# Rows of the gated state from transposing transfers of its fp16 halves

**Trace summary.** One profiled execution on the slowest core, in us unless ns is written; L12 is line 12 of the kernel. 1 busy time (PEld: TensorE's weight loads), 2 busy tenths in 40 slices (PEclk: granted clock), 3 DMA queues, 4 the chain that ended last, 5 costly groups with the idle time before them and its releaser, 6 DMA issues.

```text
span 1460.3 us, 35488 instructions
## 1 busy us (share of the span) xinstructions
PE 1363.2 (93%) x14113; PEld 1149.6 (79%) x14113; DVE 1125.6 (77%) x2635; ACT 1101.9 (75%) x2613; POOL 679.2 (47%) x1042
## 2 busy tenths in 40 slices
PE   3999999999989999999979999999989999999985
PEld 3679877898778886888868987789867898688863
DVE  4576789787887778787887877978788777878774
ACT  3766788877877778777877867887788777878763
POOL 0454355544465435553455534554436543555332
PEclk9889999999999999999999999999999999999996
DMA  5330022300233003210142102130032300321000
GB/s 164 62 70 9 1 52 48 70 2 15 41 66 63 1 9 66 59 38 1 34 70 53 23 1 59 41 69 10 9 52 62 63 9 9 59 53 30 1 8 22
DMA packets 162166, 57.56 MB, mean 39 GB/s; under 512 B 142160, under 2 KB 160848, under 8 KB 162000
## 3 DMA queue, kind: packets, MB, share of 16 engines
q1 hardware_dynamic: 162000, 55.29, 18.0%
HBM read 13.31 MB, written 8.39 MB: 15 GB/s over the span
## 4 chain that ended last, share of the span: by engine, by line
PE 76%; DVE 9%; ACT 6%; DMA 4%; SPq 2%; POOL 2%; issue 1%; ACTq 0%; DVEq 0%; POOLq 0%
PE ps L650 30%; PE ps L658 15%; PE ps L624 5%; PE ps L641 4%; PE ps L725 3%; PE ps L809 3%; PE ps L845 3%; DMA fT_lo<-p_more 2%; PE ps L741 2%; PE ps L762 2%; ACT gates L1036 2%; PE ps L713 1%; PE ps L892 1%; PE ps L933 1%; DVE neg_max L1282 1%
## 5 line engine op out<-in xcount | busy, mean ns | idle before, releaser
L650 PE MATMUL ps<-aT_hi,wt_hi 128*128 128x256 f16 x1152 | 267.1, 273 | 0.0
L650 PE MATMUL ps<-aT_hi,wt_lo 128*128 128x256 f16 x1152 | 266.9, 273 | 0.0
L584 POOL TENSOR_TENSOR rh_lo<-state,rh_hi 128x512 f16<-128x512 f32 x96 | 111.8, 1164 | 193.4 <-ACT rh_hi L1067 193.1
L658 PE MATMUL ps<-aT_lo,wt_hi 128*128 128x256 f16 x1152 | 172.6, 273 | 0.0
L1036 ACT ACTIVATE gates<-ps,neg_max 128x128 f32<-128x128 f32 x512 | 146.2, 379 | 13.6 <-DVE neg_max L1282 12.8
L556 POOL TENSOR_TENSOR state<-gates,state 128x512 f16<-128x512 f32 x64 | 76.1, 1190 | 109.5 <-ACT state L1041 109.4
L1247 DVE BATCH_NORM_STATS2 stats<-resid 128x6 f32<-128x256 f32 x320 | 120.5, 419 | 5.5
L650 PEld LDWEIGHTS ps<-aT_hi,wt_hi 128*128 128x128 f16 x1152 | 112.6, 98 | 14.3
L579 POOL TENSOR_TENSOR fT_lo<-state,fT_hi 128x512 f16<-128x512 f32 x64 | 75.6, 1181 | 102.6 <-ACT fT_hi L1086 102.6
L650 PEld LDWEIGHTS ps<-aT_hi,wt_lo 128*128 128x128 f16 x1152 | 112.7, 98 | 12.8
L658 PEld LDWEIGHTS ps<-aT_lo,wt_hi 128*128 128x128 f16 x1152 | 111.7, 98 | 13.8 <-DVE aT_lo L1323 0.2
(11 more groups left out here) (226 smaller groups left out, 4466.4 us busy)
## 6 DMA issues: line engine op xcount, KB each, us to landing
x_in<-in_x_dram SPq DMA_DIRECT2D x32, 256.0 KB, 3.0
out_dram<-gates SPq DMA_DIRECT2D x32, 256.0 KB, 2.3
gates<-in_L_gnn_w_w_dram SPq DMA_DIRECT2D x3, 512.0 KB, 4.5
state<-in_L_gnn_u_w_dram SPq DMA_DIRECT2D x2, 256.0 KB, 6.2
aT_hi<-state SPq DMA_TRANSPOSE x32, 2.4
aT_lo<-state SPq DMA_TRANSPOSE x32, 2.5
rh_hi<-state SPq DMA_TRANSPOSE x32, 2.5
rh_lo<-state SPq DMA_TRANSPOSE x32, 2.5
```

The source lines that it names most:

```text
L584: nc.gpsimd.tensor_tensor(rh_lo[g][:, :, :], rh[g], rh_hi[g][:, :, :], ALU.subtract) \
L650: nc.tensor.matmul(chunked(bank(g, b))[:, c, :], w(k, c), f_hi[:, k, :], start=start and c == 0 and k == 0 and n == 0, stop=False, skip_gr ...
L658: last = nc.tensor.matmul(chunked(bank(g, b))[:, c, :], w_hi(k, c), f_lo[:, k, :], start=False, stop=stop and k == KC - 1, skip_group_chec ...
```

**Old kernel.**

| | before |
|---|---|
| median of 3 runs | 1464.36 us |
| the profiled execution, its own time | 1462.06 us |
| its span in the profile | 1460.3 us |
| granted TensorE clock, mean | 0.972 |
| TensorE busy | 1363.2 us (93%) |
| VectorE busy | 1125.6 us (77%) |
| ScalarE busy | 1101.9 us (75%) |
| GpSimd busy | 679.2 us (47%) |
| transposing transfers | 256 |

**Task.**

```python
h = x
for _ in range(T):                                  # T = 3
    a_in = jnp.einsum('nm,bmd->bnd', in_mat, h)     # in_mat and out_mat are adj
    a_out = jnp.einsum('nm,bmd->bnd', out_mat, h)
    av = jnp.concatenate([a_in, a_out], axis=-1)
    z = jax.nn.sigmoid(_lin(av, w3_w, w3_b) + _lin(h, u3_w, u3_b))
    r = jax.nn.sigmoid(_lin(av, w4_w, w4_b) + _lin(h, u3_w, u3_b))
    hv = jnp.tanh(_lin(av, w5_w, w5_b) + _lin(r * h, u5_w, u5_b))
    h = (1.0 - z) * h + z * hv
```

**Patch.** In the first two of the three gated steps, TensorE no longer transposes the state, ScalarE no longer copies the transposed state out of PSUM to `h16_hi`, and VectorE no longer subtracts to get `h16_lo`. SyncE instead issues two transposing transfers, one from `fT_hi` as soon as ScalarE has written it and one from `fT_lo` as soon as GpSimd has written it; both halves are also inputs of the state's own products. `neighbours` waits for both transfers. In the last step the transposes on TensorE stay, since the whole fp32 value is needed there. The rows in `h16_hi` and `h16_lo` lie in another order (column half, graph, column), also where the first step writes them, and the digits of `TURNS` are new for all five engines. The core of the diff, without these digits:

```diff
...
-    + STEPS * [("a_ps", 1), ("r_ps", 1), ("z_ps", 1), ("hv_ps", 1), ("hn_ps", 1)]
+    + STEPS * [("a_ps", 1), ("r_ps", 1), ("z_ps", 1), ("hv_ps", 1)] + [("hn_ps", 1)]
...
-                                         ("hs_hid", int(t < STEPS - 1)), ("h16_hid", int(t < STEPS - 1)))]
+                                         ("hs_hid", int(t < STEPS - 1)))]
...
-    + [e for t in range(STEPS) for e in (("a_lod", 1), ("rh_done", 1), ("kept_done", 1), ("h_step", 2),
-                                         ("h16_lod", int(t < STEPS - 1)))]
+    + [e for t in range(STEPS) for e in (("a_lod", 1), ("rh_done", 1), ("kept_done", 1), ("h_step", 2))]
...
-        h16_hi = [as_rows(t) for t in q_hi]
-        h16_lo = [as_rows(t) for t in q_lo]
+        h16_hi, h16_lo = ([flat(t).rearrange("p (c i d) -> p c i d", c=KC, i=GR) for t in part] for part in (q_hi, q_lo))
+
+        def blocks_of(t):
+            return t.rearrange("p i (c d) -> p c i d", c=KC)
+
+        def turned(t):
+            return t.rearrange("p c i d -> p (c i) d")
...
+        turns = Rises(ctx, nc, "turns", ["rows_turned"] * (32 * (STEPS - 1)))
+        rows_turned = turns.kind("rows_turned")
...
+            def state_rows(g, trip, t):
+
+                if t < STEPS - 1:
+                    sp.wait_ge(hs_hid[g], hs_hid.at(g, trip, t + 1))
+                    sp.dma_start_transpose(turned(h16_hi[g]), flat(fT_hi[g])).then_inc(rows_turned[g], 16)
+                    yield
+                    sp.wait_ge(hs_lod[g], hs_lod.at(g, trip, t + 1))
+                    sp.dma_start_transpose(turned(h16_lo[g]), flat(fT_lo[g])).then_inc(rows_turned[g], 16)
...
-            program(TURNS["SP"], {"scores": scores, "load_next": load_next, "norm3": norm3})
+            program(TURNS["SP"], {"scores": scores, "state_rows": state_rows, "load_next": load_next, "norm3": norm3})
...
             def state_transpose(g, trip, _n):
 
                 pool.wait_ge(h16_split[g], h16_split.at(g, trip, 1))
-                nc.gpsimd.tensor_tensor(h16_lo[g], feat[g][:, :, :], h16_hi[g], ALU.subtract).then_inc(first_lod[g], 1)
+                nc.gpsimd.tensor_tensor(h16_lo[g], blocks_of(feat[g][:, :, :]), h16_hi[g], ALU.subtract) \
+                    .then_inc(first_lod[g], 1)
...
@@ -802,12 +817,12 @@
                     pe.wait_ge(first_lod[g], first_lod.at(g, trip, 1))
                     pe.wait_ge(hT_done[g], hT_done.at(g, trip, 1))
                 else:
-                    pe.wait_ge(h16_lod[g], h16_lod.at(g, trip, t))
+                    pe.wait_ge(rows_turned[g], rows_turned.at(g, trip, 32 * t))
                 for c in range(KC):
                     for i in range(GR):
                         for n, a in enumerate((h16_hi, h16_lo)):
                             last = nc.tensor.matmul(chunked(bank(g, 1))[:, c, i * N:(i + 1) * N],
-                                                    a[g][:, i, c * P:(c + 1) * P], adjT16[:, :],
+                                                    a[g][:, c, i, :], adjT16[:, :],
                                                     start=(n == 0), stop=(n == 1))
                 last.then_inc(a_ps[g], 1)
...
             def state_rows(g, trip, t):
 
-                pe.wait_ge(h_step[g], h_step.at(g, trip, 2 * t + 2))
-                for i in range(GR):
-                    for c in range(KC):
-                        last = nc.tensor.transpose(bank(g, 1)[:, i * D + c * P:i * D + (c + 1) * P],
-                                                   hT[g][:, c, i * N:(i + 1) * N], ident[:, :])
-                last.then_inc(hn_ps[g], 1)
+                if t == STEPS - 1:
+                    pe.wait_ge(h_step[g], h_step.at(g, trip, 2 * t + 2))
+                    for i in range(GR):
+                        for c in range(KC):
+                            last = nc.tensor.transpose(bank(g, 1)[:, i * D + c * P:i * D + (c + 1) * P],
+                                                       hT[g][:, c, i * N:(i + 1) * N], ident[:, :])
+                    last.then_inc(hn_ps[g], 1)
...
-                nc.scalar.activation(h16_hi[g], feat[g][:, :, :], ACT.Copy).then_inc(h16_split[g], 1)
+                nc.scalar.activation(h16_hi[g], blocks_of(feat[g][:, :, :]), ACT.Copy).then_inc(h16_split[g], 1)
...
-            def state_rows(g, trip, t):
-                if t < STEPS - 1:
-                    act.wait_ge(hn_ps[g], hn_ps.at(g, trip, t + 1))
-                    nc.scalar.activation(flat(h16_hi[g]), bank(g, 1), ACT.Copy).then_inc(h16_hid[g], 1)
-
...
             def state_rows(g, trip, t):
-                if t < STEPS - 1:
-                    dve.wait_ge(h16_hid[g], h16_hid.at(g, trip, t + 1))
-                    v.tensor_tensor(flat(h16_lo[g]), bank(g, 1), flat(h16_hi[g]), ALU.subtract) \
-                        .then_inc(h16_lod[g], 1)
-                else:
-                    dve.wait_ge(hn_ps[g], hn_ps.at(g, trip, STEPS))
+                if t == STEPS - 1:
+                    dve.wait_ge(hn_ps[g], hn_ps.at(g, trip, 1))
                     v.scalar_tensor_tensor(whole(resid[g]), bank(g, 1), 1.0 / 2 ** STEPS, whole(feat[g]), ALU.mult,
                                            ALU.add).then_inc(resid_done[g], 1)
                     dve.wait_ge(resid_done[g], resid_done.at(g, trip, 1))

...
```

More of the change, by code:

```diff
@@ L43 @@
     "PE":
[L44 to L63, removed]
@@ L64 @@
-    "DVE":
[L65 to L77, removed]
@@ L78 @@
-    "ACT":
[L79 to L94, removed]
@@ L95 @@
-    "POOL":
[L96 to L102, removed]
@@ L103 @@
-    "SP":
[L104 to L107, removed]
+        "03120010110201132200131202301303200201001331111122002002200003202201300311111330113010001100223311002112"
+        "21101010201001000203131220132211112001100221230222120200323121333011010330302120031221030003232103022021"
@@ new lines @@
+        "01311321010231210302112311000203110033232231133201010220302302003100010121211330222300200320023010102211"
+        "30331111223010000323201130021232213031212101330313100313102231320212002221330121111303022131230302013032"
+        "32212100200121001223300313311223330201222321001233022311003102103303121321331221132300110202230031330120"
+        "30331122300331112021021320100203232032032203021121031331102102030102102033110022233121303221133110303110"
+        "03301122331202002122313201111230301223113002332010322320221100211000122233003131133232020123200231120332"
@@ new lines @@
+        "32010130121300311322331132211320031130200223001310233031133220010332211032121010003223203203220131020213"
+        "11330112021300002123301100231321230231122101301330130313012233202200112231130221113030122112030332013032"
+        "32202101200112002122330033131120203321323020211233203200113120130303322132111323113320011020220003131320"
+        "30133122300332110210312200110200323202332023110221310330112021030110203230112003312213023211211300313300"
+        "31310122331202001222131302231311001221210330321030233212201002021100122330031331133232202012322010123302"
@@ new lines @@
+        "02110033121033031122313231213120301312002020301331203033112230033122011023121010023223003203202301122131"
+        "01331021020310021200331102012233123032112131003313010331012233202002211321310122331100122113330203201032"
+        "23221010200211002312300321331123332010232022201133022013100312103303312121312321132030311200202300133123"
+        "03302112300133122101023210100303222023032203101022131313012102031100202330110102232321303112321100133130"
+        "03301122331202020213123102111203301222113003320130323220121002102100212330031321312303202133022202113302"
@@ new lines @@
+        "20130130121030333122131123211233100102032320001313230103123320031132021102321010030032222303221310002213"
+        "11330111202301000022331102033211023231122103103313100331021132320210022312131221130103112200233103323301"
+        "21212001202231322331311322332322231321222131312313333123233223211323322333333223222233333222333333333333",
+    "DVE":
+        "01003120110012120201322133033022003110123102102020320131010131030011320101012001221012021021300020312130"
+        "01310230121001302003210120123010120113320110211202320122311203302301012012302102320230022331332230101201"
+        "32030123123013230133011303020031320132012130132023012003210012011201310203211032320120133031210121312313"
+        "12220212130132001330213201230221322030223331320021032130120320311320133201330130300210313023120123210310"
+        "23021030120012011013102200312132302103213012311032112311222021133203102303210312012302210322302323031320"
+        "23101203103202113231032303130101303020331210230121031320230210301200120101132101023021323210201330123110"
+        "23112321212302112033102303012132010232120322303223313022301023101021302312301332031301033002033012113021"
+        "21230130230120032100121010231101023203123302102130123101231123213122021213030132030123120120321203223022"
```

(38 more changed lines are left out.)

**Forecast.** TensorE, busy for 93% of the span, was taken as the bound. From 1464 us, 27 us of its issue time went and 7 us of waits for new transfers came: 1444 us, range 1426 to 1467.

**Outcome.** Faster: a run takes 1.7% less time than it did.

The changed kernel takes 1441.18 us (median of four runs, 1436.46 to 1442.1) against 1464.72 us: a ratio of 0.983, 95% interval 0.9805 to 0.9854, or 23.5 us less. The forecast was 1444 us, in a range of 1426 to 1467.

The account below looks back on a forecast made before the run.

Parts of the forecast that it names:

- TensorE's share: Four weight loads per round hold TensorE's issue for 0.42 us; over 64 rounds about 27 us leave it.
- The step that failed: Removed ScalarE copies (38 us) and VectorE subtractions (44 us) lie mostly off TensorE's path; no gain was counted.
- The price of the transfers: TensorE's waits for the 128 new transfers: half as many as existing ones, which cost 13.5 us, so about 7 us.
- some more: Unsized time that the engines' new orders would add, beside the 7 us for the new transfers.
- The way to the other side: SyncE's queue and new orders delay rounds; TensorE idles 3.1 us in 16, 50 us, about 1487 us; slower 0.20.
- the sum of 20 us: Whole-kernel gain: 27 us leaving TensorE less 7 us of waits for the new transfers, 1464 to 1444 us.

**Why the time came out as forecast, with two of its terms wrong.**

**Main cause.** The change takes work out of three engines whose turns are all tied to each other, pays for it with transfers, and has new orders, in which that payment stayed small. The largest part of the gain is TensorE's: put back one at a time into the new kernel (1441.2 us), its transposes cost 30 us, a subtraction per round on VectorE 16 us, and a copy on ScalarE with it another 8 us. Without the 128 new transfers, where the products wait only for GpSimd's half of the state, the kernel takes 14.5 us less. Added up from these separate runs, some 54 us of work left and 14.5 came; the measured gain is 23.5 us.

**TensorE's share was right.** The forecast took 0.42 us of issue time in each of 64 rounds, 27 us; putting the transposes back alone cost 30 us, with TensorE's idle time nearly unchanged (105.3 and 107.7 us).

**The step that failed: ScalarE's and VectorE's work was called mostly off TensorE's path, and given no time.** With one copy on ScalarE and one subtraction on VectorE put back in each round, in an otherwise unchanged new kernel, the time went to 1464.9 us, 24 us more. VectorE is busy for only 77% of the span there, but it takes its turns in a fixed order, so an added instruction delays those behind it, and TensorE's waits for VectorE grew from 41 to 59 us. The share of busy time did not show this. The 24 us are not an exact price of what was removed: the subtractions put back took 54 us against 44 us, because 19 of them ran for 0.8 to 1.6 us beside GpSimd, and all of them read the state in SBUF instead of PSUM. The Trainium skill, TensorE: Matmul & The Clock Gate, Part 4: PE-mode transpose, says that a transpose on TensorE ends in PSUM and needs a VectorE copy behind it. The trace of the kernel before agrees: each round of transposes was followed by a ScalarE instruction of 0.59 us and a VectorE instruction of 0.68 us that read PSUM.

**The price of the transfers was undersized.** The forecast put it at 7 us, half of 13.5 us that TensorE's products waited for existing transfers. That was one row of three; together they are 19.3 us in 17 places, and half of that is about 10 us. The same view of the new kernel reads 7.9 us for the new transfers, but taking them away gave 14.5 us, of which 10.1 us are idle time of TensorE. The weight loads ahead of those products waited 14.4 us, so that view came closer. The rows came 4.50 us behind the state at the median (the forecast said about 4.3), against 3.18 before, and the product waited for them in 23 of 64 rounds.

**What the new orders cost was left as "some more".** 23.5 = 30 + 24 - 14.5 - 16: by these differences the same old work would take about 1480 us in the new orders, 16 us more than in its own. This is an estimate by adding up, not a run. It holds only as far as added work costs what removed work gave, its terms are each good to about 5 us, and the 10 us by which VectorE's added work was longer than the removed one are in it. The attempt to run it, the old rounds placed by hand in the new orders, took 1514.7 us, and 71.3 us of that are waits of the transposes for the state that the placing made. So the size of this last term stays open.

**The way to the other side was real.** The forecast feared that rounds come late and TensorE waits 3.1 us in one of four. In the new orders TensorE waited in 23 of 64 rounds, but never longer than 1.6 us. With the new transfers in the old orders, its turn at the product came 3.6 us behind the state at the median instead of 5.1 us, and the rows 5.3 us behind it instead of 4.5 us, as ScalarE and GpSimd started on the halves late. TensorE waited for the rows in 56 of 64 rounds, 128.1 us, and the kernel took 1586.2 us. The Trainium skill, DMA: Bandwidth & Descriptors, Rules for kernel authors, advises to issue a transfer early, compute, and wait late, so that its fixed cost overlaps. The traces agree: TensorE's loads waited 14.4 us for the same transfers in the new orders and 128.1 us in the old ones.

So it was luck that the sum of 20 us came close to 23.5 us: a missing gain (up to 24 us) and an undersized price (7.5 us for the transfers, and an open amount for the orders) nearly cancelled. What is shown is that work like the removed one, put back, costs as much as the whole gain or more, on TensorE alone (30 us) and on ScalarE and VectorE alone (24 us). With turns placed by hand, the new orders brought nothing without the transfers (1514.7 us), and the transfers nothing without the new orders (1586.2 us).

**What to carry to other kernels.**

Price the work that leaves every engine with a fixed order, not only the one with the highest busy share: here 55 us of added work on an engine that is busy for 75% of the span cost 16 us. Look at how long a stand-in takes before its cost is read as that of the work it stands for: these subtractions were to take 44 us. When a short step through engines is replaced by a transfer with a longer way, move its consumer's turn as well, since the kernel with the transfers gained 23.5 us in new orders and lost 122 us in old ones, with some turns placed by hand. Read a span as busy plus idle time of the bounding engine: a fall of 29.4 us in busy time and a rise of 8.2 us in idle time is the first sign that something was given back.

**What was not expected of the hardware.**

A transposing transfer of 128 x 512 fp16 values landed in 2.4 to 2.6 us at the median both with 256 and with 384 of them in the program, and the share of time in which the DMA engines were busy rose only from 19% to 26%. Each issue held SyncE for 1.19 us or more (1.65 us in the round shown), yet this seldom delayed the rows: GpSimd ended the low half about 1.24 us behind the high one, and its transfer went out 0.03 us later at the median.

Two VectorE subtractions of one shape behaved differently beside GpSimd. The one put back reads two tiles in SBUF; it took 0.68 us at the median and up to 1.65 us, and every one over 0.8 us (20 of 64, with VectorE's alone put back) started while GpSimd was at work. The removed one read PSUM and SBUF; 46 of 64 started while GpSimd was at work, and none took more than 0.69 us. The two differ in where their inputs lie, and also in when their turns come; no run separates these.

TensorE's busy time is not its work alone: with the same 13,857 instructions it was 1333.8 us in the new kernel and 1344.3 us with the VectorE subtractions put back.
